# The layers' first product in two rounded parts and three passes

## The edit

The weights `wa` and the turned rows `zT` are each held as a rounded upper part and a lower part in float32r, and the first product is formed in three passes (upper x upper, upper x lower, lower x upper), twelve matmuls of 512 columns a group. VectorE splits `wa` at the start of each layer stage. ScalarE copies each half of the turned rows twice, once whole and once rounded; POOL subtracts the second from the first. The parts lie in a ring of four groups, and rows are turned three groups ahead instead of two; three groups are turned and copied before the loop, the third between the first product of group 0 and its relu.

```diff
@@ -1692,7 +1692,9 @@
         wa, wb_whole, ba_col, bb_b, ng_b, nb_b = weights.wa, weights.wb, weights.ba_col, weights.bb_b, weights.ng_b, weights.nb_b
         wb = [sb(f"wb_{n}", [P, KH, HID], F32R) for n in ("hi", "lo")]
         means = sb("means", [P, KH + 1])
+        wa_parts = [sb(f"wa_{n}", [P, KH, HID], F32R) for n in ("hi", "lo")]
         zT = sb("zT", [P, 2, KH, GROUP])
+        zT_parts = [sb(f"zT_{n}", [P, R, KH, GROUP], F32R) for n in ("hi", "lo")]
         aT = [sb(f"aT_{n}", [P, 2, KH, GROUP], F32R) for n in ("hi", "lo")]
         h_row = sb("h_row4", [P, R, SUB, HID])
         z = sb("z", [P, R, SUB, HID])
@@ -1704,6 +1706,7 @@
         zT_ps = [ps(f"zT_ps{i}", [P, GROUP]) for i in range(4)]
 
         split = sem("split4")
+        apart = sem("apart")
         h_in = [sem(f"h4_in{u}") for u in range(R)]
         h_out = sem("h4_out")
         a_done = done("a_done")
@@ -1718,6 +1721,7 @@
         h_done = done("h_done4")
         zT_tp = done("zT_tp")
         zT_done = done("zT_done", 4)
+        zT_lo = done("zT_lo")
         ctx.callback(stage.clear)
         block = ctx.enter_context(nc.Block())
         T = GROUPS
@@ -1746,11 +1750,12 @@
             def first(g, u):
                 for m in range(KH):
                     if m == 0:
-                        pe.wait_ge(zT_done.sem, zT_done.after(g * KH + 1))
+                        pe.wait_ge(zT_lo.sem, zT_lo.after(g * KH + 1))
                     pe.wait_ge(a_lo.sem, a_lo.room(g * KH + m))
-                    for k in range(KH):
-                        mm = nc.tensor.matmul(a_ps[m][:], wa[:, k, m * P:(m + 1) * P], zT[:, u % 2, k, :],
-                                              start=(k == 0), stop=(k == KH - 1))
+                    for a, b in ((0, 0), (0, 1), (1, 0)):
+                        for k in range(KH):
+                            mm = nc.tensor.matmul(a_ps[m][:], wa_parts[a][:, k, m * P:(m + 1) * P], zT_parts[b][:, u % R, k, :],
+                                                  start=(a == b == 0 and k == 0), stop=(a == 1 and k == KH - 1))
                     mm.then_inc(a_done.sem, 1)
 
             def second(g, u, s):
@@ -1775,14 +1780,16 @@
 
             turn(0, 0)
             turn(1, 1)
+            pe.wait_ge(apart, 2)
             first(0, 0)
+            turn(2, 2)
             pe.wait_ge(split, SPLITS)
 
             def step(g, u, q):
                 if inside(g + 1, T) and inside(g, T):
                     first(g + 1, u + 1)
-                if inside(g + 2, T) and inside(g, T):
-                    turn(g + 2, u)
+                if inside(g + 3, T) and inside(g, T):
+                    turn(g + 3, u + 3)
                 if inside(g, T):
                     for s in range(SUB):
                         second(g, u, s)
@@ -1797,9 +1804,12 @@
             def copy(g, u):
                 for c in range(KH):
                     act.wait_ge(zT_tp.sem, zT_tp.after(g * KH + c))
+                    if inside(g - R, T):
+                        act.wait_ge(a_done.sem, a_done.after((g - R) * KH + 1))
                     if inside(g - 2, T):
-                        act.wait_ge(a_done.sem, a_done.after((g - 2) * KH + 1))
-                    nc.scalar.activation(zT[:, u % 2, c, :], zT_ps[u % 2 * KH + c][:], ACT.Copy).then_inc(zT_done.sem, 1)
+                        act.wait_ge(zT_lo.sem, zT_lo.after((g - 2) * KH + c))
+                    nc.scalar.activation(zT[:, u % 2, c, :], zT_ps[u % 2 * KH + c][:], ACT.Copy)
+                    nc.scalar.activation(zT_parts[0][:, u % R, c, :], zT_ps[u % 2 * KH + c][:], ACT.Copy).then_inc(zT_done.sem, 1)
 
             def relu(g, u, m):
                 act.wait_ge(a_done.sem, a_done.after(g * KH + m))
@@ -1810,6 +1820,7 @@
 
             copy(0, 0)
             copy(1, 1)
+            copy(2, 2)
             for m in range(KH):
                 relu(0, 0, m)
 
@@ -1817,8 +1828,8 @@
                 if inside(g + 1, T) and inside(g, T):
                     for m in range(KH):
                         relu(g + 1, u + 1, m)
-                if inside(g + 2, T) and inside(g, T):
-                    copy(g + 2, u)
+                if inside(g + 3, T) and inside(g, T):
+                    copy(g + 3, u + 3)
                 if inside(g, T):
                     if inside(g - 1, T):
                         act.wait_ge(square_done.sem, square_done.after(g - 1))
@@ -1836,13 +1847,26 @@
 
         @block.gpsimd
         def _(pool):
+            def rest(g, u):
+                for c in range(KH):
+                    pool.wait_ge(zT_done.sem, zT_done.after(g * KH + c))
+                    if inside(g - R, T):
+                        pool.wait_ge(a_done.sem, a_done.after((g - R) * KH + 1))
+                    nc.gpsimd.tensor_tensor(zT_parts[1][:, u % R, c, :], zT[:, u % 2, c, :], zT_parts[0][:, u % R, c, :].bitcast(F32),
+                                            ALU.subtract).then_inc(zT_lo.sem, 1)
+
+            for g in range(3):
+                rest(g, g)
+
             def step(g, u, q):
+                if inside(g + 3, T):
+                    rest(g + 3, u + 3)
                 pool.wait_ge(gain_done.sem, gain_done.after(g))
                 for s in range(SUB):
                     ins = nc.gpsimd.tensor_tensor(z[:, u, s, :], z[:, u, s, :], nb_b[:], ALU.add)
                 ins.then_inc(affine_done.sem, 1)
 
-            run(pool, T, R, 0, step)
+            run(pool, T, R, 0, step, last=R)
 
         @block.vector
         def _(dve):
@@ -1856,6 +1880,9 @@
                 v.tensor_tensor(aT[1][:, u % 2, m, :], a_ps[m][:], aT[0][:, u % 2, m, :].bitcast(F32),
                                 ALU.subtract).then_inc(a_lo.sem, 1)
 
+            v.tensor_copy(wa_parts[0][:], wa[:]).then_inc(apart, 1)
+            dve.wait_ge(apart, 1)
+            v.tensor_tensor(wa_parts[1][:], wa[:], wa_parts[0][:].bitcast(F32), ALU.subtract).then_inc(apart, 1)
             v.tensor_reduce(means[:, 0:KH], wb_whole[:], AX.X, ALU.add).then_inc(split, 1)
             v.tensor_reduce(means[:, KH:KH + 1], bb_b[:], AX.X, ALU.add).then_inc(split, 1)
             dve.wait_ge(split, 2)
```

## The program it belongs to

```python
for i in range(N_LAYERS):                       # 3
    agg = jax.ops.segment_sum(h[src], dst, num_segments=n)
    z = h + agg
    z = jax.nn.relu(z @ layer_Wa[i] + layer_ba[i])      # 256 x 256, the first product
    z = z @ layer_Wb[i] + layer_bb[i]                   # 256 x 256, the second
    z = jax.nn.relu(layernorm(z, layer_ng[i], layer_nb[i]))
    h = h + z
delta = jax.nn.relu(h @ Wd1 + bd1) @ Wd2 + bd2
return layernorm(x + delta, out_g, out_b)
```

## Where the time went without the edit

| what | value |
| --- | --- |
| time, median of 3 runs | 3513.75 us (3509.48 to 3514.38) |
| the profiled execution: its time, its span | 3511.69 us, 3509.8 us |
| TensorE (PE) busy | 2897.9 us, 83% of the span |
| VectorE (DVE) busy | 2139.9 us, 61% |
| ScalarE (ACT) busy | 1752.5 us, 50% |
| POOL busy | 1447.4 us, 41% |
| granted TensorE clock, mean | 0.932 of full speed |
| POOL additions of 128 x 256 in the layers (L1842) | 240, 748 ns each |
| POOL additions of 128 x 1024 in the output stage (L2022) | 80, 2404 ns each |

### One profiled run, no edit

How to read it: one execution, slowest core, us unless ns; L and a number is a source line. 1 busy time by engine, 2 the same in 40 slices (tenths; PEclk the granted TensorE clock), 3 DMA queues, 4 the chain that set the end, 5 groups by cost and what they waited for, 6 DMA issues and landing times. The chain is left out here.

```text
span 3509.8 us, 58470 instructions
## 1 busy us (share of the span) xinstructions
PE 2897.9 (83%) x17260; PEld 2422.5 (69%) x17260; DVE 2139.9 (61%) x3888; ACT 1752.5 (50%) x3559; POOL 1447.4 (41%) x1521
## 2 busy tenths in 40 slices
PE   0899992335676999999999978967977895999998
PEld 0799981223455999999999856745755664888886
DVE  7466666778663666666666424732752575777777
ACT  0566550012143444444444355744754673777777
POOL 1677507771082222222222373365347332333333
PEclk9999995557698999999999999999999997999999
DMA  0555534431554333333333233433343343444443
GB/s 6 161 158 151 157 119 135 124 113 58 190 162 135 120 120 120 118 118 120 120 120 120 83 103 94 144 117 101 120 133 105 101 138 126 150 150 150 150 150 139
DMA packets 246427, 438.65 MB, mean 125 GB/s; under 512 B 36748, under 2 KB 165558, under 8 KB 246278
## 3 DMA queue, kind: packets, MB, share of 16 engines
q1 hardware_dynamic: 154518, 284.34, 25.0%
q10 hardware_dynamic: 61840, 87.75, 6.8%
q0 software_dynamic: 29920, 64.64, 6.8%
HBM read 279.34 MB, written 157.06 MB: 124 GB/s over the span
## 5 line engine op out<-in xcount | busy, mean ns | idle before, releaser
L1283 POOL TENSOR_TENSOR mid_x_buf<-mid_x_buf,mid_bd_b 128x256 f32<-128x256 f32 x320 | 237.6, 778 | 666.1 <-ACT mid_xn L1400 666.1
L2022 POOL TENSOR_TENSOR post_x1o<-post_x1b,post_bb_b 128x1024 f32<-128x1024 f32 x80 | 192.3, 2404 | 378.0 <-DMA post_x1b<-x1b_rows 378.0
L1625 PE MATMUL sum_bank<-sum_h_src,sum_sel_l 128*128 x1056 | 268.3, 400 | 92.7 <-SPq L1594 62.3
L1605 POOL DMA_INDIRECT sum_h_src<-h_rows,packed x294 | 283.5, 964 | 89.5 <-issue 84.4
L1842 POOL TENSOR_TENSOR layer_z<-layer_z,weights_nb_b 128x256 f32<-128x256 f32 x240 | 171.6, 748 | 339.2 <-DVE layer_z L1886 339.2
L1625 PEld LDWEIGHTS sum_bank<-sum_h_src,sum_sel_l 128*128 128x128 f32 x1056 | 195.6, 195 | 166.6 <-issue 143.0
L1654 DVE TENSOR_TENSOR sum_sel_l<-iota_row,pointers 128x512 f32<-128x512 f32 x132 | 91.1, 694 | 289.2 <-PE sum_bank L1625 278.2
L1515 DVE TENSOR_TENSOR mid_hidT_lo<-mid_hid,mid_hidT_hi 128x256 fp32r<-128x256 f32 x160 | 94.0, 587 | 241.8 <-ACT mid_hidT_hi L1415 241.8
L1752 PE MATMUL layer_a_ps<-layer_zT,weights_wa 128*128 128x512 f32 x480 | 216.4, 594 | 1.3 <-DVE layer_aT_lo L1856 1.3
L577 DVE TENSOR_TENSOR pre_xT_lo<-pre_xT_ps,pre_xT_hi 128x1024 fp32r<-128x1024 f32 x80 | 98.0, 1225 | 162.5 <-ACT pre_xT_hi L512 162.5
L1241 PE MATMUL mid_w_ps<-mid_xnT_hi,inputs_w_hi 128*128 128x256 f32 x1280 | 181.8, 284 | 1.3 <-DVE mid_xnT_lo L1479 1.0
(11 more groups left out here) (275 smaller groups left out, 8137.8 us busy)
## 6 DMA issues: line engine op xcount, KB each, us to landing
x1b_rows<-mid_x_buf ACTq DMA_DIRECT2D x80, 512.0 KB, 3.4
post_x1b<-x1b_rows SPq DMA_DIRECT2D x80, 512.0 KB, 3.4
pre_x_buf<-in_x_dram SPq DMA_DIRECT2D x79, 512.0 KB, 3.7
mid_x_buf<-in_x_dram SPq DMA_DIRECT2D x79, 512.0 KB, 4.5
out_dram<-post_x1o SPq DMA_DIRECT2D x78, 512.0 KB, 2.6
layer_h_row<-h_rows SPq DMA_DIRECT2D x60, 512.0 KB, 4.4
h_rows<-rows SPq DMA_DIRECT2D x60, 512.0 KB
scores_prow<-pair_pointers SPq DMA_DIRECT2D x44, 256.0 KB, 3.5
```

The costliest lines, as they stand in the source:

```text
L1283: ins = nc.gpsimd.tensor_tensor(x_buf[:, s, n:n + HID], x_buf[:, s, n:n + HID], bd2_b[:, n:n + HID], ALU.add)
L1605: pool.indirect_dma_start(out=h_src[:, i, :], out_offset=None, in_=h_dram, in_offset=bass.IndirectOffsetOnAxis(ap=env.packed[:, i, 0:1], a ...
L1625: nc.tensor.matmul(bank[:, bass.ds(tile & (BANKS - 1), 1), 0:HID], sel[:, k // QUAD % R, u, :], h_src[:, bass.ds(item, 1), :], start=False ...
L2022: nc.gpsimd.tensor_tensor(x1o[:, r, :], x1b[:, u % RB, :], bb_b[:], ALU.add).then_inc(x1o_done.sem, 1)
```

## Forecast, written ahead of the run

TensorE was taken to bound the layer stage before at 7.44 us a group, ScalarE after at about 6.9. Three layers, each 10.3 us won less 5.4 lost, gave about 14 us, from 3513.75 to 3500 us, range 3488 to 3513.

## On the chip

Change in run time: +0.97%.

| what | before | after |
| --- | --- | --- |
| time, median | 3514.07 us (4 runs) | 3549.99 us (4 runs, 3544.57 to 3555.04) |
| ratio | | 1.0097, 95% interval 1.0076 to 1.0118 |
| span of the profiled execution | 3509.8 us | 3547.2 us |
| first `layer` stage, from its first transpose to the next stage's first memset | 166.43 us | 179.34 us |
| of it, up to the second group's first product | 7.39 us | 14.23 us |

The kernel became 36 us slower. The first layer stage grew by 12.9 us and the second by 12.4; the third grew by 10.2 us up to its last update of the rows, so the three are nearly the whole of it. In the first stage 6.8 us lie before the second group's product and 6.1 us behind it, where 10.3 us were to be won.

The account below looks back on a forecast made before the run.

Parts of the forecast that it names:

- 10.3 us were to be won: Layer stage: 0.54 us less per group, over the nineteen groups after the first, gives 10.3 us a layer.
- TensorE bounds the layer stages before, at 7.44 us a group: Layer stage before: TensorE runs groups with hardly a gap, period 7.44 us; ScalarE, busy 5.69 us a group, does not bound.
- The first product shrinks by 0.71 us, to a TensorE period of 6.73 us: First product: twelve rounded instructions take 2.89 us instead of 3.60 for eight full-precision ones; TensorE period about 6.73 us.
- ScalarE with two more copies becomes the bound at 6.9 us: Layer stage: two more copies, 1.08 us, raise ScalarE to 6.77 us a group; with waits it bounds at about 6.9.
- Two POOL subtractions, 1.3 us each, three groups ahead, "are hidden": Layer stage: two 512-column subtractions, about 1.3 us each, bring POOL to some 5.4 us a group, hidden by running ahead.
- The second group's product comes 5.4 us later in each stage: Each layer's start: first product about 1.6 us later, second group's following after 7.8 instead of 4.0 us; 5.4 us lost.
- The strongest way to end slower, ScalarE nearly full at 7.25 us a group: Layer stage: ScalarE, waiting in order, needs 7.25 us; 3.6 us won against 5.4 lost, about 3519 us; slower: 0.09.
- The sum: Whole kernel: three layers times (10.3 less 5.4) is about 14 us, from 3513.75 to 3500 us.

## Review

### Why the prediction was wrong

The forecast was 3500 us, faster than before; measured were 3550.0 us against 3514.1. The main cause: each group's two new POOL subtractions and VectorE's instructions with two SBUF operands cannot run at the same time. With POOL's addition they form a closed chain of 7.84 us a group, longer than the 6.73 us that TensorE now needs and longer than the 7.44 us of before. With the subtractions cut to 8 columns the same kernel took 3491.7 us instead of 3550: 58 us for the subtractions, against a gain of 21 us that the rest of the change brings.

- **TensorE bounds the layer stages before, at 7.44 us a group: right.** It was busy all of 80 us in mid-stage.
- **The first product shrinks by 0.71 us, to a TensorE period of 6.73 us: right.** From start to start it shrank from 3.43 to 2.75 us, and without the subtractions' work the groups start 6.73 to 6.76 us apart. About 0.3 us of this are the two PSUM banks of the second product: with four, the groups that came before the loop set in started 6.45 to 6.47 us apart.
- **ScalarE with two more copies becomes the bound at 6.9 us: wrong, and without weight.** Without the subtractions' work ScalarE was busy 76.45 of 80 us and TensorE all 80. ScalarE's work was 6.4 us a group and not 6.77, as the two copies added 0.74 us and not 1.08; 6.73 instead of 6.9 would have made the gain a little larger than forecast.
- **Two POOL subtractions, 1.3 us each, three groups ahead, "are hidden": this is the step that failed.** The duration was right (1.26 to 1.30 us where nothing is in the way), and in mid-stage nobody waits for their result. But they delay VectorE: the update of the rows rose from 1.22 to 1.95 us, the four gains from 1.67 to 2.50, 1.56 us a group on an engine that had some 1.7 us of slack in a period of 7.44, and less in a shorter one. The chain closes: POOL's addition 2.81 us, first subtraction 1.27, VectorE's update between them about 0.97, second subtraction 1.27, rest of the gains 1.55, and then the next addition, which waits for the gains; together 7.87 us, measured 7.84. With POOL's subtraction cut to 8 columns and a memset behind it, 1.15 us in all, nothing was lost (3491.6 us), though POOL was busy 69.2 of 80 us, against 63.7 in the changed kernel; so it is POOL's reading of SBUF and not its time. With the addition cut away instead, the time was 3488.8 us: the subtractions alone fit, the sum does not. The terms of this sum are read from the changed kernel's own trace; it was tested on the kernel before, where 5.33 us plus two subtractions foretells 7.43 us for a subtraction of 1.05 us and 7.87 for one of 1.27. With a pair of 1.05 us that nobody uses the period stayed at TensorE's 7.44 and the time at 3514.4 us; with a pair of 1.29 us the period rose to 7.81 and the time by 21 us.
- **The second group's product comes 5.4 us later in each stage: right in kind, short by 1.4 us.** It came 6.8 us later. The first group's product came 1.6 us later, as forecast; from it to the second group's it took 9.3 us, where 7.8 were forecast. TensorE waited 3.67 us for a relu that stood behind the third group's copies. The rest of the miss goes with a lower clock: the first product took 4.58 us there, with a granted clock of 0.65 between 2139 and 2152 us (in part at 1.2 GHz, in part at 2.4), and 2.82 us in a run with 0.87 in that stretch; in both TensorE had just been idle for 4.3 to 4.4 us at the border of the stages, and why the clock differed stays open. With the relu ahead of those copies the product came after 9.3 us instead of 14.2, and the kernel took 3532.8 us.
- **The strongest way to end slower, ScalarE nearly full at 7.25 us a group: the wrong engine.** The period did end above 7.25 us, by the chain of POOL and VectorE.
- **The sum:** three times 10.3 less 5.4 is 14.7 us, which the prediction took as about 14; the difference is without weight.

Balance of the first layer stage: from the second group's first product to its end it took 165.1 us (179.3 less 14.2), before the change 159.0 (166.4 less 7.4), and with the subtractions cut 147.6 (159.5 less 11.9). The product in three passes won 11.5 us there (10.3 forecast) and the subtractions took 17.5 back; with 6.8 us at the start the stage is 12.9 us longer.

Two PSUM banks for the second product add to it: with four the time was 3530.2 us, TensorE's wait moved to the first product, and the period was still 7.62 us. Of the 20 us won none lie at the start of a stage, where the second group's product came after 14.2 us with two banks and with four; in the first stage 2.5 us come from the steady period, 2.5 from the first five groups and 1.5 from the end. Why the banks shorten the loop by 0.2 us was not tried.

The Trainium skill, "SBUF — State Buffer", section "Who interferes with whom", says that VectorE and POOL share a pair of SBUF ports, that a VectorE instruction with two SBUF inputs contends with a POOL instruction that reads SBUF and not with one that only writes it. The runs agree on both: 0.48 us became up to 1.32 us for one gain under a subtraction, and stayed 0.48 under a memset. The trace of the kernel before held a hint: POOL's additions took 0.74 us at the median, but three of the 240 took 1.63, one at the end of each layer, and each of these had begun 0.16 us into VectorE's update of the rows (the first at 2298.47 us, the update from 2298.31 to 2299.52).

### What to carry to other kernels

Before work is moved to an idle POOL, add up, for one period, POOL's instructions that read SBUF and VectorE's instructions that take both operands from SBUF; where the two engines also wait for each other's results, as here, the two lists can behave like one engine. Here the sum passed TensorE's period, and an engine that was 37% busy in mid-stage became half of the bound. Take the sum as a warning and not as a forecast: the recorded durations add up to 2.81 + 2 x 1.27 + 1.22 + 1.67 = 8.24 us where the period was 7.84, and to 7.80 with subtractions of 1.05 us, where the kernel before stayed at 7.44. It is still to be tested whether the instructions meet.

Work for POOL that only writes left the instructions with two SBUF operands alone, but not every instruction of VectorE: beside memsets a scaling of 128 x 256 with one SBUF operand took 1.14 to 1.17 us instead of 0.35.

And an experiment with a stand-in must have the duration of the real instruction: 1.05 us instead of 1.27 turned a loss of 21 us into nothing.

### What the runs showed of the hardware

- A lengthened instruction shows the other engine's occupation, not its own work: one POOL subtraction of 128 x 8 took 0.20 us, and 1.09 us when it met VectorE's update.
- VectorE's instructions with one operand in PSUM were not touched: the lower part of `aT` (128 x 512, from PSUM and SBUF) took 0.68 us beside POOL's additions, and none of its 120 instances in the changed kernel took over 0.69. But instructions with a single SBUF operand and an SBUF result were: at the stage's start a scaling of 128 x 256 rose from 0.35 to 1.30 us and a cast of 128 x 512 from 0.43 to 1.39, beside the four subtractions; the scaling rose to 1.14 to 1.17 us beside memsets too, while the cast did not meet one. The same section of the Trainium skill names cast and `tensor_scalar` among the operations that can take the shared pair, and the trace agrees.
- The loop sets in only when all its parts are there: in the first layer the third, fourth and fifth group start 6.77 us apart, and the pair of subtractions takes 2.5 us, until VectorE's first update at 2176.0 us; from then on the pair takes 3.5 us, and from the group after next the period is 7.84.
- POOL's subtraction of 128 x 512 took 1.05 us with the same tensor as both operands and a float32 result, 1.26 to 1.30 with two tensors and a float32r result. Which of the two differences makes it longer was not tried.
